# Attention outputs and feed-forward inputs turned by transposing DMAs, and Q's first parts in front of tiles 4 to 8 of the ramp

**Trace summary.** One profiled execution on the slowest core, in us unless ns is written; L12 is line 12 of the kernel. 1 busy time (PEld: TensorE's weight loads), 2 busy tenths in 40 slices (PEclk: granted clock), 3 DMA queues, 4 the chain that ended last, 5 costly groups with the idle time before them and its releaser, 6 DMA issues.

```text
span 3330.9 us, 57032 instructions; the slowest of 8 cores (3309.0 to 3330.9 us)
## 1 busy us (share of the span) xinstructions
PE 3261.4 (98%) x19984; PEld 1714.2 (51%) x19984; DVE 1535.8 (46%) x4293; ACT 997.5 (30%) x1774; POOL 81.9 (2%) x161
## 2 busy tenths in 40 slices
PE   4999999999999999999999999999999999999997
PEld 4765555555555555544444444444644444644443
DVE  5846666666666666641010135310365512234345
ACT  3645665665665665631010101010300000200002
POOL 1000000000000000000000000000000000000000
PEclk9889999999999999999999999999999999999999
DMA  9927768767666766776233487642566533278897
GB/s 163 159 33 101 97 94 109 98 92 108 94 91 90 104 95 99 116 235 166 90 103 90 105 243 174 170 122 89 164 150 165 150 90 86 90 224 256 277 276 229
DMA packets 132037, 456.69 MB, mean 137 GB/s; under 512 B 15152, under 2 KB 58800, under 8 KB 113328
## 3 DMA queue, kind: packets, MB, share of 16 engines
q0 software_dynamic: 16464, 145.44, 32.5%
q1 hardware_dynamic: 104928, 257.26, 24.9%
q10 hardware_dynamic: 10368, 50.34, 5.2%
HBM read 506.14 MB, written 159.38 MB: 200 GB/s over the span
## 4 chain that ended last, share of the span: by engine, by line
PE 96%; DVE 2%; DMA 1%; DVEq 0%; issue 0%; another core or an unknown queue 0%; POOL 0%; ACT 0%; ACTq 0%; SPq 0%; POOLq 0%
PE pb L532 27%; PE pb L590 26%; PE pb L729 26%; PE pb L641 5%; PE pb L625 3%; DMA BIG<-xin 1%; PE pb L711 1%; PE pb L574 1%; PE pb L576 1%; PE pb L557 1%; PE pb L667 1%; PE pb L651 1%; PE pb L621 1%; PE pb L619 1%; PE pb L738 1%; DVE stx L949 1%
## 5 line engine op out<-in xcount | busy, mean ns | idle before, releaser
L532 PE MATMUL pb<-BIG,WREG 128*128 128x512 bf16 x4096 | 1059.7, 382 | 0.0
L729 PE MATMUL pb<-WREG,BIG 128*128 128x512 bf16 x4096 | 905.3, 379 | 0.0
L590 PE MATMUL pb<-WREG,BIG 128*128 128x512 bf16 x4096 | 885.3, 379 | 0.0
L729 PEld LDWEIGHTS pb<-WREG,BIG 128*128 128x128 bf16 x4096 | 400.5, 98 | 481.4
L590 PEld LDWEIGHTS pb<-WREG,BIG 128*128 128x128 bf16 x4096 | 400.4, 98 | 481.5
L532 PEld LDWEIGHTS pb<-BIG,WREG 128*128 128x128 bf16 x4096 | 382.6, 98 | 323.1 <-issue 30.4
L843 ACT ACTIVATE WREG<-pb 128x512 bf16<-128x512 f32 x704 | 415.6, 599 | 274.8 <-PE pb L625 223.0
L1124 DVE BATCH_NORM_STATS2 XREG<-XREG 128x6 f32<-128x512 bf16 x128 | 88.4, 694 | 694.4 <-ACT XREG L878 694.3
L878 ACT CAST XREG<-pb 128x512 bf16<-128x512 f32 x128 | 75.0, 586 | 718.8 <-PE pb L590 717.7
L853 ACT COPY XREG<-pb 128x387 f32<-128x387 f32 x512 | 246.6, 482 | 143.7 <-PE pb L641 142.0
L641 PEld LDWEIGHTS pb<-XREG,WREG 128*128 128x128 bf16 x3072 | 219.3, 98 | 114.1 <-issue 5.6
(11 more groups left out here) (108 smaller groups left out, 2028.3 us busy)
## 6 DMA issues: line engine op xcount, KB each, us to landing
WREG<-s_w SPq DMA_DIRECT2D x296, 512.0 KB, 5.0
WREG<-wq POOLq DMA_DIRECT2D x32, 1024.0 KB, 10.6
s_w<-wo POOLq DMA_DIRECT2D x32, 1024.0 KB, 27.4
s_w<-wb POOLq DMA_DIRECT2D x32, 1024.0 KB, 27.1
y<-XREG ACTq DMA_DIRECT2D x48, 512.0 KB, 9.7
BIG<-xin POOLq DMA_DIRECT2D x20, 1024.0 KB, 60.3
s_at<-WREG SPq DMA_DIRECT2D x128, 128.0 KB, 9.7
BIG<-s_at SPq DMA_DIRECT2D x16, 1024.0 KB, 16.3
```

The source lines that it names most:

```text
L532: mm = pe.matmul(bank[:], lhs[:, kt * 128:kt * 128 + 128], BT[:, x0:x0 + 4, kt * 128:kt * 128 + 128], start=(kt == 0), stop=(kt == KT - 1))
L590: mm = pe.matmul(pb[tt][:], RR[:, g, 4 * pc + k, 128 * tt:128 * tt + 128], WP[pc][:, 512 * k:512 * k + 512], start=(pc == 0 and k == 0), s ...
L729: mm = pe.matmul(pb[bank][:], RR[:, 1, 4 * pc + k, 128 * tt:128 * tt + 128], WP[pc][:, 512 * k:512 * k + 512], start=(pc == 0 and k == 0), ...
```

**Timings so far.**

| | us |
|---|---|
| median of 3 runs | 3314.0 |
| lowest and highest | 3313.56, 3335.9 |
| profiled execution, its own time | 3332.48 |
| span of its slowest core | 3330.9 |
| spans of the 8 cores | 3309.0 to 3330.9 |

**Computes.**

```python
# x: (2, 8192, 4096); 32 query heads of 128, one K head and one V head
def _sliding_window_attn(Q, K, V, scale, window):      # window 512, half 256
    for i in range(0, S, half):
        end = min(i + window, S)
        attn = sigmoid(einsum('bhqd,bkd->bhqk', Q[:, :, i:end], K[:, i:end]) * scale)
        attn = attn / sum(attn, axis=-1, keepdims=True)
        wout = einsum('bhqk,bkd->bhqd', attn, V[:, i:end])
        # overlapping windows are blended with alpha = linspace(0, 1)
        ...
# attention block: Q = xn @ Wq.T, K = xn @ Wk.T, V = xn @ Wv.T, rotary on Q and K
x = x + layernorm(attention(layernorm(x)) @ Wo.T)
# feed-forward block, f = layernorm(x)
gate = softmax(f @ W_gate.T);  thr = sigmoid(f @ W_thr + b_thr) * 0.125
w = relu(gate - thr);  w = w / sum(w)            # 8 experts of rank 16
x = x + layernorm(f @ W_base.T + b_base + 2 * einsum('nd,erd,ne,eor->no', f, A_w, w, B_w))
```

**Change tried.** The combined attention output of a piece goes from VectorE straight into OT and is stored in s_at with the tokens on the partitions (rows of 128 elements); the reads from s_at are DMAs that transpose. TensorE's transposes of the attention output and VectorE's copies of them are gone. Both turns are done by eight DMAs each that transpose a normalized tile from SBUF to SBUF; for that the last pass of the output projection (ci 15) and pass 7 of the feed-forward go tile by tile instead of weight piece by weight piece, and a tile's turn is issued once its last matmul is done. In the ramp, VectorE computes the norm of the next tile before the statistics of the one after for tiles up to 8 (before: up to 3), and 16 parts of Q (head 0 and head 1, queries 0) stand in front of the transposes of tiles 4 to 8, where they stood between those of tiles 4 to 11.

```diff
-RAMP_PLAN = [(4, 8, [(0, 0)]), (8, 12, [(1, 0)]), (12, 16, [(0, 1), (1, 1)]), (16, 20, [(0, 2)])]
+RAMP_FILL = {4: [(0, p) for p in range(4)], 5: [(0, 4), (0, 5)], 6: [(0, 6), (0, 7)],
+             7: [(1, p) for p in range(4)], 8: [(1, p) for p in range(4, 8)]}
+RAMP_PLAN = [(12, 16, [(0, 1), (1, 1)]), (16, 20, [(0, 2)])]
 RAMP_REST = [(0, 3), (1, 2), (1, 3)]
...
+        close = []
+        if r > 0:
+            close.append(("f", r - 1, 3))
+            if r % 4 == 0:
+                close.append(("k", r // 4 - 1))
+        if r in RAMP_FILL:
+            out += close + [("q", n, 0, p) for n, p in RAMP_FILL[r]]
+            close = []
         for k in range(4):
             out.append(("t", r, k))
-            if k == 0 and r > 0:
-                out.append(("f", r - 1, 3))
-                if r % 4 == 0:
-                    out.append(("k", r // 4 - 1))
-            elif k > 0:
+            if k == 0:
+                out += close
+            else:
                 out.append(("f", r, k - 1))
             out += todo[len(todo) * k // 4:len(todo) * (k + 1) // 4]
...
-            if k == 3 and g >= 2:
+            if k == 3 and g >= 1:
                 count = {NP - 1: 1, NP: 3, NP + 1: 4}.get(g, 0)
                 steps += early[:count]
                 del early[:count]
-                steps.append(("t", g - 2))
+                if g <= NP:
+                    steps.append(("st", g - 1))
...
-    s_at = dscr("s_at", (H, 128, TOK), BF16)
+    s_at = dscr("s_at", (2, 128, H, 8, 128), BF16)
...
-                sp.dma_start(
-                    out=RR[:, g, 4 * hb:4 * hb + 4, :],
-                    in_=s_at.ap()[4 * hb:4 * hb + 4, :, 1024 * g:1024 * g + 1024].transpose([1, 0, 2])
+                sp.dma_start_transpose(
+                    out=RR[:, g, 4 * hb:4 * hb + 4, :].rearrange("p h (t q) -> p (h t) q", t=8),
+                    in_=s_at.ap()[g, :, 4 * hb:4 * hb + 4].rearrange("q h t c -> q (h t c)")
                 ).then_inc(at_ld[hb], 16)
 
             for ev in ATT:
-                if ev[0] == "t":
+                if ev[0] == "st":
                     n, i = PIECES[ev[1]]
                     slot = ev[1] % 4
-                    sp.wait_ge(ot_dv, ev[1] + 1)
-                    sp.dma_start(out=s_at.ap()[n, :, 512 * i:512 * i + 512],
-                                 in_=OT[slot]).then_inc(at_st[slot], 16)
+                    sp.wait_ge(comb_dv, 2 * ev[1] + 2)
+                    sp.dma_start(out=s_at.ap()[i // 2, :, n, 4 * (i % 2):4 * (i % 2) + 4, :],
+                                 in_=OT[slot].rearrange("p (t c) -> p t c", t=4)).then_inc(at_st[slot], 16)
...
+                    if ci == 15:
+                        continue
...
+            def turn_tile(g, tt):
+                sp.wait_ge(yn_dv, 8 * g + tt + 1)
+                sp.dma_start_transpose(out=RR[:, 1, :, 128 * tt:128 * tt + 128],
+                                       in_=BT[:, tt, :]).then_inc(tn_ld[tt], 16)
+
+            for tt in range(8):
+                if tt == 7:
+                    for pc in range(4):
+                        w_load(128 + pc)
+                sp.wait_ge(o_pe, 120 + tt + 1)
+                turn_tile(0, tt)
+                sp.wait_ge(o_ac, 120 + tt + 1)
+                stage_store(s_a.ap()[8 + tt], tt, 7, None)
+            for pc in range(4, 8):
+                w_load(128 + pc)
...
-                    sp.wait_ge(t2_pe, 32)
                     for tt in range(1, 8):
+                        sp.wait_ge(tn_ld[tt], 16)
                         a_load(1, tt)
                 for p, (pg, c, tiles, banks) in enumerate(F_PASS):
                     if pg != g:
+                        continue
+                    if p == 7:
+                        for tt in range(8):
+                            if tt == 7:
+                                for pc in range(4):
+                                    w_load(192 + pc)
+                            sp.wait_ge(f_pe, F_FIRST[7] + tt + 1)
+                            turn_tile(1, tt)
+                            sp.wait_ge(f_dv, 56 + tt + 1)
+                            stage_store(s_f.ap()[tt], tt, c, None)
+                        for pc in range(4, 8):
+                            w_load(192 + pc)
                         continue
...
-                else:
-                    g = ev[1]
-                    pe.wait_ge(comb_dv, 2 * g + 2)
-                    if g >= 1:
-                        pe.wait_ge(ot_dv, g)
-                    for j in range(4):
-                        mm = pe.transpose(pbt[7][:, 128 * j:128 * j + 128], OB[(4 * g + j) % 8], ident[:])
-                    mm.then_inc(t_pe, 1)
-
-            def turn_part(g, tt, grp):
-                if grp == 0:
-                    pe.wait_ge(yn_dv, 8 * g + tt + 1)
-                if tt == 0 and g == 0:
-                    pe.wait_ge(o_ac, 120 + grp + 1)
-                elif tt == 0:
-                    pe.wait_ge(f_dv, 56 + grp + 1)
-                elif TURN_COPY[g, tt - 1, grp] == "ac":
-                    pe.wait_ge(t2_ac, turn_count(g, tt - 1, grp, "ac"))
-                else:
-                    pe.wait_ge(t2_dv, turn_count(g, tt - 1, grp, "dv"))
-                for k in range(8):
-                    kt = 8 * grp + k
-                    mm = pe.transpose(pbt[grp][:, 128 * k:128 * k + 128],
-                                      BT[:, tt, kt * 128:kt * 128 + 128], ident[:])
-                mm.then_inc(t2_pe, 1)
 
             for g in range(2):
                 for c in range(8):
                     ci = 8 * g + c
+                    if ci == 15:
+                        for tt in range(8):
+                            pe.wait_ge(o_ac, 8 * 14 + tt + 1)
+                            for pc in range(8):
+                                if tt == 0:
+                                    pe.wait_ge(w_ld[pc], 16 * 16)
+                                mm = out_part(1, 15, pc, tt)
+                                if pc == 7:
+                                    mm.then_inc(o_pe, 1)
+                                elif tt == 7:
+                                    mm.then_inc(w_pe, 1)
+                        continue
...
-                                if ci == 15 and 3 <= tt <= 6:
-                                    turn_part(0, 0, tt - 3)
...
-                pe.wait_ge(t2_ac, turn_count(g, tt, 3, "ac"))
-                pe.wait_ge(t2_dv, turn_count(g, tt, 3, "dv"))
+                pe.wait_ge(tn_ld[tt], 16 * (g + 1))
...
-                    if tt < 7:
-                        for grp in range(4):
-                            turn_part(g, tt + 1, grp)
                     gate(g, tt)
 
                 def base(p, pc, tt):
                     bank = F_PASS[p][3][F_PASS[p][2].index(tt)]
-                    if pc == 0 and F_PREV[p, tt] is not None and p != 8:
+                    if pc == 0 and F_PREV[p, tt] is not None and not (p == 8 and tt >= 4):
                         pe.wait_ge(f_dv, F_PREV[p, tt] + 1)
+                    elif pc == 0 and tt < 4:
+                        pe.wait_ge(o_ac, 120 + tt + 1)
...
-                    if p == F_LAST:
+                    if p in (7, F_LAST):
                         for tt in tiles:
                             for pc in range(8):
                                 if tt == tiles[0]:
                                     pe.wait_ge(w_ld[pc], 16 * (16 + p + 1))
-                                base(p, pc, tt)
+                                mm = base(p, pc, tt)
+                                if p == 7 and tt == 7 and pc < 7:
+                                    mm.then_inc(w_pe, 1)
                             adapted(p, tt)
...
-                        if grp == (1 if r < 3 else 0):
+                        if grp == (1 if r < 3 else 2 if r < 8 else 0):
...
-                    if r < 3:
+                    if r < 8:
                         x_norm(r + 1)
+                        for late in ropes:
+                            ramp_rope(late)
+                        ropes = []
                         x_stats(r + 2)
...
-                if g >= 2 and hf == 0:
-                    v.wait_ge(t_pe, g - 1)
+                if g >= 4 and hf == 0:
+                    v.wait_ge(at_st[g % 4], 16 * (g // 4))
                 for j in range(2):
-                    last = v.scalar_tensor_tensor(OB[(4 * g + 2 * hf + j) % 8], of[:, j, 2, 0:128],
+                    last = v.scalar_tensor_tensor(OT[g % 4][:, 256 * hf + 128 * j:256 * hf + 128 * j + 128],
+                                                  of[:, j, 2, 0:128],
                                                   cfa[:, 2 * j + 1:2 * j + 2], of[:, j, 1, 0:128],
                                                   op0=OP.mult, op1=OP.add)
...
-                elif ev[0] == "t":
-                    g = ev[1]
-                    v.wait_ge(t_pe, g + 1)
-                    if g >= 4:
-                        v.wait_ge(at_st[g % 4], 16 * (g // 4))
```

(41 more changed lines are left out.)

**Estimate beforehand.** TensorE was taken to bound the kernel; 3314 less at most 89 us gained, plus 13 us coming back (turn waits, late output stores), gave 3238 us, 8 times in 10 between 3216 and 3300.

**After the run.** New time over old: 0.9958, so close to no change.

| | before | after |
|---|---|---|
| median of 15 runs, us | 3314.0 | 3301.36 |
| span of the profiled run's slowest core, us | 3330.9 | 3299.7 |

The ratio after to before is 0.9958, with a 95% interval from 0.9948 to 0.9967: about 13 us are gained, where 76 were forecast. The rows are those of core 5.

The account below looks back on a forecast made before the run.

Parts of the forecast that it names:

- TensorE is the limit and VectorE can't take over: Attention, 400 to 1000 us: TensorE busy all 600 us, 96% of the chain of waits; VectorE busy 408.87 us, losing copies.
- 1024 transposes are worth 82.7 us: On TensorE: 512 attention-output transposes, 49.4 us busy plus 1.1 us of waits, and 512 of the turns, 32.2 us.
- Q's parts fill holes of the ramp, worth 6 us: Ramp, 40 to 120 us: TensorE stands for 12.2 and 5.2 us; Q's parts fill holes, gaining 6 us.
- A transposing DMA of 1 MB keeps up with the turns, which wait about 5 us each: Both turns: a DMA under about 7 us keeps up, the last landing under the gates; about 5 us wait each.
- Transposing loads at the attention's end cost 3 us: Attention's end: transposing loads stand ahead of output stores on the same queue, which may cost 3 us.
- Stores in 256-byte rows raise the share of DMA: Attention-output stores: 256-byte rows raise the DMA share from 0.71 but leave room.
- The other side: Turns: 16 us per 1 MB DMA, each turn waiting 65 us, output stores blocked 50 us; about 3405 us; slower by over 1%: 0.13.

**Why the prediction was wrong.**

The kernel was forecast to take 3238 us, 76 less than before, and took 3301.36 us, 13 less. The main cause is that two other steps of the kernel were made to wait, and gave back about 40 of the 55 us that the transposes were worth: the first attention score came 21.1 us later (247.9 instead of 226.8 us), and the stretch from the last score to the first gate became 18.6 us longer (910.3 instead of 891.7 us). With the ramp put back as before, and the second half's transposing loads spread over passes without casting loads, the kernel took 3264.53 us. The other part of the miss is the worth of the transposes themselves, 54.6 us and not the 82.7 us that the forecast counted. Point by point:

- **TensorE is the limit and VectorE can't take over.** Right. From 400 to 1000 us TensorE is busy for 600 us in both kernels, VectorE for 396.75 after.
- **1024 transposes are worth 82.7 us.** Wrong size: the busy time of a line was taken as its price. TensorE's instructions overlap, and the end of each is modelled: a 128-column transpose is drawn 219 ns long, while its neighbours in the stream run at the same time, so the busy times of the lines add up to 3852.6 us in the kernel before, where the engine was busy for 3261.4. What a removed instruction gives back here is its distance to the next. With the 512 attention transposes done twice, the kernel before took 3341.47 us, 27 us more or 53 ns each; their removal shortened the distance from first to last score matmul by 27.4 us. At that price all 1024 are worth 54.6 us, an estimate from the 53 ns. The stretch from the first gate to the first feed-forward matmul lost 224 of them, 11.9 us at that price, and became only 6.8 us shorter: TensorE waited 2.5 us for the last tile's turn, and the 32 gate matmuls behind the wait took 3.46 us, 108 ns each, where the 224 ahead of it took 14.12 us, 63 ns each. The Trainium skill's page "TensorE: Matmul & The Clock Gate", section "Wait — 56ns, not 53.3ns?", gives 128 columns at 2.4 GHz a spacing of 55 to 56 ns; this case's trace agrees, with 0.22 us for four.
- **Q's parts fill holes of the ramp, worth 6 us.** The step that failed outright: the ramp lost 21.1 us. The prediction counted TensorE's idle time and didn't follow the order on VectorE. VectorE's first rotary step on K now stands ahead of tile 6's statistics and waits 14.0 us for a table that lands at 93 us, since SyncE only asks for it once tile 6 has been loaded; and each norm stands ahead of the next statistics and waits for a square root that ScalarE computes later (17.8 us of such waits from 40 to 200 us, 5.2 before). TensorE, short of tiles, stood for 17.4 us from 80 to 120 us, where it had stood for 7.7. With the whole ramp as before, the first score came 18.7 us earlier. With the rotary step alone held back by one tile it came 9.5 us earlier. The rest lies with the norms put first, with ScalarE's square roots behind its third copy, or with Q's parts in front of the transposes; these were not run apart, and which it is stays open.
- **A transposing DMA of 1 MB keeps up with the turns, which wait about 5 us each.** Right in kind, and better than forecast: one lands in 6.7 us (median), and TensorE waited 2.5 us in one of the two turns. That wait was for the last tile, whose DMA was issued right behind four weight loads and landed in 15.4 us; so it did not always come in time under the gates.
- **Transposing loads at the attention's end cost 3 us.** The other step that failed: it looked at the output stores behind the first seven loads and not at the weights behind the next eight. Eight plain loads had held SyncE's program for 19.23 us; eight transposing ones held it for 61.15 us. The weights of the second pass were issued behind them, TensorE waited 21.2 us for them, and the granted clock from 1480 to 1520 us was 0.70. The eighth of them alone took 17.2 us, beside two casting loads. With these loads spread over four later passes the wait was gone and the kernel took 3284.66 us, 17 us less than with them in one block.
- **Stores in 256-byte rows raise the share of DMA.** Wrong reading of the layout: in s_at, indexed (half, token, head, block, column), the four blocks of a piece lie side by side, so a row is 4 x 128 bfloat16 numbers, 1 KB as before, and the share from 400 to 1000 us was 0.68 after and 0.71 before.
- **The other side** was to come from slow turning, 16 us for 1 MB. That is not what took the gain: a transposing DMA is fast, but it holds the queue that issues it, and it gets slow beside casting loads.

So of the 54.6 us, 21.1 went back in the ramp and 18.6 at the attention's end and in the passes behind it. The stretch behind the last feed-forward matmul became 3.9 us shorter for a reason that wasn't looked into.

**What to carry to other kernels.**

Price a TensorE instruction by the distance between neighbours in a dense stretch (55 ns for these transposes), not by the busy time of its line (96 ns). Before moving work off an engine, write down which program now issues it, how long that program is held, and what stands behind it: here the weights. And when a step moves up in an engine's order, ask what it waits for (here a table that lands at 93 us), because all that stands behind it waits too.

**What the runs showed of the hardware.**

- A transposing DMA of 1 MB held SyncE's program for about 5 us, and landed in 7 to 9 us (medians). In the changed kernel the spread over the cores was 4.1 to 8.9 us for reads from HBM with no casting load beside them, and 4.7 to 5.6 us for all but the last tile of each turn in SBUF. The last tile of the first turn, issued right behind four weight loads of 512 KB and with no casting load near, held it for 9.6 to 11.6 us. Plain loads of the same size held it for a median of 1.7 us in the kernel before and landed in 16 us with several in flight.
- Beside casting loads (float32 in HBM, bfloat16 in SBUF) from GpSimd a transposing read held SyncE for 16.9 to 19.5 us, by core, in the changed kernel, and for 18.6 to 55.1 us with the reads spread one per pass, where the last one met the casting loads of the residual. On the core with 55.1 us the DMA engines showed a share of 1.24 and moved 65 GB/s, against 0.60 and 151 GB/s in the same stretch with the casting loads alone. With the reads moved away from casting loads, none held SyncE for over 7.7 us on any core. The Trainium skill's page "DMA: Bandwidth & Descriptors", section "Issuing engines are not separate DMA queues", says that DMAs from all three issuing engines interleave on the same 16 DMA engines. The trace agrees as far as that: from 1860 to 1940 us on that core, the packets of the hardware queue took 93.5% of the 16 engines' time and those of GpSimd's queue 31.2%. Why the two kinds slow each other so much, and why on some cores far more than on others, was not shown.
